# A graph attention kernel: GpSimd raises four columns to a power twice a group, between its gathers

### What is the reference?

```python
alpha = leaky_relu(a_src[src] + a_dst[dst] + a_edge, 0.2)      # edges x 8 heads
m = segment_max(alpha, dst)
ex = exp(alpha - m[dst])
alpha = ex / (segment_sum(ex, dst)[dst] + 1e-16)
msg = xp[src] * alpha[:, :, None]                              # edges x 8 x 32
out = segment_sum(msg, dst)
```

### Which lines change?

Behind the gathers of tiles 2 and 9 of each group GpSimd raises four columns of the constant tile row_iota to the power 0.5 (cst column 1) and writes them to a new tile, pause, which nothing reads. Each but the first waits on a semaphore of its own for the power before it. Both edge stages do it.

```diff
@@ edges, tiles and semaphores
         al = tmp("al", [P, P])
+        pause = tmp("pause", [P, 4])
...
-        names = ("idx", "rows0", "rows1", "rows2", "pieces", ...
+        names = ("idx", "rest", "rows0", "rows1", "rows2", "pieces", ...
@@ edges, GpSimd
         def _(pool):
+            cst = v["cst"]
             pool.sem_inc(s_on, 1)
...
                     nc.gpsimd.indirect_dma_start(
                         out=rows[:, (16 * g + k) % RT, :], out_offset=None, in_=table[0:NP],
                         in_offset=bass.IndirectOffsetOnAxis(ap=idx[:, g % 3, k:k + 1], axis=0)).then_inc(s[f"rows{g % 3}"], 16)
+                    if k in (2, 9):
+                        rests = 2 * g + (k == 9)
+                        if rests > 0:
+                            pool.wait_ge(s["rest"], rests)
+                        nc.gpsimd.tensor_tensor(pause[:], row_iota[:, 1:5], cst[:, 1:2].broadcast_to((P, 4)), ALU.pow
+                                                ).then_inc(s["rest"], 1)
```

More of the change, by code:

```diff
@@ L656, in edges @@
         ps_a, ps_b = (pb(f"e{layer}_ps_{n}", [P, 512], ctx) for n in "ab")
-        names = ("idx", "rows0", "rows1", "rows2", "pieces", "eattr0", "eattr1", "rel0", "rel1", "hotT", "part",
+        names = ("idx", "rest", "rows0", "rows1", "rows2", "pieces", "eattr0", "eattr1", "rel0", "rel1", "hotT", "part",
                  "scores", "leaky", "turned", "less", "ex", "prob", "probT", "msg", "sum", "window", "taken",
```

### What does the profiler show before the change?

The page is one execution under the profiler, slowest core; times in us unless marked ns, Lnnn a source line. Parts: engine busy times, 40 slices in busy tenths (PEclk is TensorE's granted clock), DMA queues, the critical chain, the costliest instruction groups (busy, mean ns, idle before and its releaser), DMA issues. The chain is left out here.

```text
span 2960.8 us, 57945 instructions
## 1 busy us (share of the span) xinstructions
PE 2310.1 (78%) x15613; PEld 1976.9 (67%) x15614; DVE 2136.3 (72%) x6397; ACT 1139.0 (38%) x3915; POOL 2017.1 (68%) x2267
## 2 busy tenths in 40 slices
PE   5568788887887888856878778778778868499897
PEld 4456676676676667635767767767667746388786
DVE  7368778777787788616777877778778867666565
ACT  4234444444444545522333333333333446322222
POOL 4577777777777776367777777777777646266665
PEclk9678888887888889867888888888888879699999
DMA  8755556655655554145666665665655525545442
GB/s 258 213 158 168 170 161 171 170 169 165 170 161 170 165 163 139 56 135 164 173 181 174 172 177 163 179 181 166 180 177 162 140 92 191 129 158 161 128 120 89
DMA packets 282288, 475.28 MB, mean 161 GB/s; under 512 B 69093, under 2 KB 191613, under 8 KB 282021
## 3 DMA queue, kind: packets, MB, share of 16 engines
q0 software_dynamic: 96816, 288.39, 34.5%
q1 hardware_dynamic: 120884, 137.12, 15.7%
q10 hardware_dynamic: 64320, 46.56, 4.9%
HBM read 398.19 MB, written 75.78 MB: 160 GB/s over the span
## 5 line engine op out<-in xcount | busy, mean ns | idle before, releaser
L708 POOL DMA_INDIRECT e_rows<-table,e_idx x1662 | 1579.5, 950 | 539.6 <-issue 355.0
L1103 PE MATMUL e_ps_sum<-e_hot,e_msg 128*128 128x128 f32 x6656 | 1049.0, 316 | 54.6 <-DVE e_msg L748 48.8
L1103 PEld LDWEIGHTS e_ps_sum<-e_hot,e_msg 128*128 128x128 f32 x6656 | 959.7, 224 | 133.8 <-DVE e_msg L748 94.7
L952 ACT ACTIVATE acc<-e_ps_sum 128x256 f32 x1664 | 639.9, 385 | 938.8 <-PE e_ps_sum L1103 729.3
L748 DVE TENSOR_TENSOR e_msg<-e_rows,e_ps_pr 128x256 f32<-128x256 f32 x1664 | 655.6, 411 | 19.3 <-PE e_ps_pr L1094 3.1
L1090 PE MATMUL e_ps_al<-ident,e_al 128*128 128x128 f32 x104 | 43.2, 415 | 381.3 <-DVE e_al L774 379.9
L755 DVE COPY e_idx<-src_sb 128x16 int32<-128x16 int32 x104 | 20.3, 199 | 393.4 <-DMA e_rows<-table,e_idx 393.2
L1083 PE MATMUL e_ps_al<-e_dst_score,e_hotT 128*128 x3328 | 286.6, 180 | 4.0 <-issue 0.7
L1090 PEld LDWEIGHTS e_ps_al<-ident,e_al 128*128 128x128 f32 x104 | 17.1, 165 | 400.5 <-DVE e_al L774 400.3
L723 DVE TENSOR_TENSOR e_hot<-e_ps_pr,rel 128x508 f32<-128x508 f32 x416 | 281.9, 678 | 0.0
L1083 PEld LDWEIGHTS e_ps_al<-e_dst_score,e_hotT 128*128 128x128 bf16 x3328 | 223.6, 100 | 70.8 <-issue 5.9
(11 more groups left out here) (371 smaller groups left out, 3530.4 us busy)
## 6 DMA issues: line engine op xcount, KB each, us to landing
e_relb<-rel_rows SPq DMA_DIRECT2D x104, 512.0 KB, 4.9
e_rows<-table,e_idx POOLq DMA_INDIRECT x1662
e_eattr<-in_edge_b SPq DMA_DIRECT2D x104, 128.0 KB, 5.0
e_xT<-turned_x ACTq DMA_DIRECT2D x100, 128.0 KB, 3.8
e_xr<-in_x ACTq DMA_DIRECT2D x100, 128.0 KB, 3.4
node<-l_row SPq DMA_DIRECT2D x25, 512.0 KB, 3.1
table<-t_row SPq DMA_DIRECT2D x25, 276.0 KB, 3.6
table<-j_row SPq DMA_DIRECT2D x25, 276.0 KB, 2.4
```

Source lines behind the costliest of these rows:

```text
L708: nc.gpsimd.indirect_dma_start(out=rows[:, (16 * g + k) % RT, :], out_offset=None, in_=table[0:NP], in_offset=bass.IndirectOffsetOnAxis(ap ...
L952: nc.scalar.activation(acc[:, :, bass.ds(at[k + e], P)], ps_sum[pair % 3][:, e], ACT.Copy).then_inc(s["window"], 1)
L1103: op = nc.tensor.matmul(ps_sum[pair % 3][:, e, a], msg[:, (16 * g + k + e) % RM, a * P:a * P + P], hot[:, (4 * g + k // 4) % RH, (k + e) % ...
```

### What were the times without the change?

| | |
|---|---|
| time, median of 3 runs | 2968.01 us (2962.93 to 2972.37) |
| profiled execution | 2963.75 us, span 2960.8 us |
| busy, PE | 2310.1 us (78%) |
| busy, DVE (VectorE) | 2136.3 us (72%) |
| busy, POOL (GpSimd) | 2017.1 us (68%) |
| busy, ACT (ScalarE) | 1139.0 us (38%) |
| first and last gather begin | 117.7 and 2355.0 us |
| 110 to 1230 us (first edge stage) | PE 885.89, DVE 846.27, POOL 802.13 us busy |
| 1330 to 2360 us (second edge stage) | PE 802.56, DVE 799.41, POOL 766.96 us busy |

### What was predicted before the run?

GpSimd's stream of gathers was taken to bound the kernel where the change acts. 208 powers at 1.15 us, 239 us, less some 27 us filled from longer gaps, add 212 us to 2968: 3180 us, range 3140 to 3230.

### Faster or slower?

The edit cost 6.3% of the run time.

The kernel takes 3156.23 us (3154.92 to 3159.25, 8 runs) against 2968.39 us (2962.91 to 2977.15, 8 runs): ratio 1.0632, interval 1.0618 to 1.0646, or 187.8 us more.

The account below looks back on a forecast made before the run.

Parts of the forecast that it names:

- That the gathers set the pace: Edge stages: GpSimd starts a gather every 1.25 us; VectorE idles 393 us over 98 groups until each group's last gather lands.
- The rival by which the messages and TensorE carry the group: Edge stages: powers vanish in GpSimd's idle time, kernel takes 2968 us; chance of staying within 0.3% given as 0.02.
- The end of the kernel behind the last gather: The tails, where all gathers are already issued, were to stay as they were.
- How much idle time was really spare: GpSimd before gathers: of 539.6 us idle, 499 us is fixed gap, leaving about 41 us, roughly 0.4 us a group.
- 27 of 41: GpSimd's longer gaps: some 27 us of the about 41 us above the fixed gap were to be filled by powers.
- That the power behind tile 9 meets none of them: GpSimd, late in a group: this power meets no longer gap, while the one behind tile 2 fills most of it.
- The duration of a power: GpSimd's added powers: about 0.16 us a column, so four columns take 1.04 to 1.11 us.
- What stands around a power: GpSimd's stream: 0 to 0.2 us of issue around each power, 208 x 1.15 us = 239 us in all.
- the forecast 212 us: Whole kernel: the predicted loss, 239 us for 208 powers less some 27 us filled from the longer gaps.

### Why was the prediction right, and which term was too large?

**The cause.** The kernel got slower by 187.8 us because the 208 powers stand in GpSimd's stream of gathers, which sets the pace of both edge stages. In the profiled executions the powers add 222.7 us, the gathers' own durations 22.6 us, and 48.1 us of idle time between gathers go away: 197.2 us, against 196.9 us of span. With a copy of the same four columns in place of each power the kernel took 2978.6 us against 2964.7 for the kernel before, so it is the duration of the power and not the interruption. With 238.2 us of added work on VectorE instead it took 2961.5 us, so added work cost time on the engine that sets the pace and none on one that waits for it.

**That the gathers set the pace: right.** The prediction read it from VectorE standing idle 393 us before its index copies until a group's gathers had landed. After the change that idle time is 580 us, 187 us more, which is the loss seen from VectorE. With sums put on VectorE and no powers it fell to 195 us at an unchanged time, which a mere reflection of VectorE's own pace would not have done. The rival by which the messages and TensorE carry the group, and the powers vanish in idle time of GpSimd, is thereby out: the kernel took 188 us longer, and TensorE's wait for VectorE's scores grew from 380 to 594 us. The end of the kernel behind the last gather stayed as forecast, 605.8 us before and 604.1 us after.

**How much idle time was really spare: right in kind, and the size in part by luck.** The prediction split the 539.6 us idle before the gathers into a fixed 0.30 us for each of 1662 gathers and some 41 us of real waits, of which about 27 us were to be filled. Only 26 of the 41 us were waits for a slot (174.2 us ended by a message, less 495 x 0.30); the rest is the first gather of each stage waiting 10 us for its indices, before and after alike, and gaps a little above 0.30 us. All 26 us were used up, so "27 of 41" met the number by two errors that cancel. The waits also lie at two gathers of a group, those of tiles 5 and 6, and not in one gap. Only the power behind tile 2 was said to meet them: alone it costs 87.2 us, the one behind tile 9 alone 105.9 us. That the power behind tile 9 meets none of them was too strict, as alone it left 18 of the 26 us.

**The duration of a power: right.** Four columns were to take 1.04 to 1.11 us, from 0.72 us for two columns and 8.32 us for fifty; they took 1.05 on the mean.

**What stands around a power: too large, and this is most of the 24 us between 3180 and 3156.** The prediction added the power to the stream with 0 to 0.2 us of issue around it, 1.15 us in all; no row gave a figure for this issue time. It overlaps instead with a part of the fixed gap: without a power 0.30 us lie between two gathers, with one 0.01 to 0.02 us ahead of it and 0.19 us behind it. From start to start the step grows by 0.95 us, less than the power's own 1.05 us, and the gather that follows is 0.07 us longer. That makes 1.02 us, or 208 x 0.13 = 27 us less than forecast. Against it stand about 8 us for which the prediction had no term: the gathers that don't follow a power are some 5 ns longer each, for a reason that stays open. By the profiled executions the loss is so 15 us below the forecast 212 us, and by the medians, which lie 9 us closer together, 24 us. The copy shows the overlap plainly: it takes 0.19 us and lengthens the step by 0.06 us. The Trainium skill, Perfetto Trace Analysis, section GPSIMD Engine Instruction, says that GpSimd's profiled durations don't compose and that its operations should be timed by the spacing of their starts. The trace agrees: by its duration a power is 1.05 us, and the spacing of the gathers on both sides of it grows by 0.95 us.

### What carries over to other kernels?

Find the engine that sets the pace by who waits for whom once a group, and take as spare only the part of its idle time that is above its fixed gap: here 1662 x 0.30 us looked like 499 us of room and took in about 0.1 us of each added power. Price an operation in such a stream by the step from start to start, with the gather that follows. Where in a group it stands matters when a wait follows close behind: 87 us against 106 us for the same 104 powers. Work that must be done somewhere goes to an engine that waits; VectorE took in 238 us at no cost in time.

### What did the runs show of the hardware?

- Another operation between two gathers on GpSimd takes the place of a part of the 0.30 us gap: with a copy of 0.20 us in between, the idle time was 0.00 us ahead of it and 0.16 us behind it, with a power of 1.05 us 0.02 and 0.19 us.
- The first gather behind another operation is longer than the rest: 1.02 us behind a power in place of 0.95, and 0.97 us behind a copy. Behind a power the second gather is longer too, 0.97 us.
- Over all gathers the median went from 946 to 953 ns with the powers, and was 946 ns with the copies. The gathers that stand directly behind a power, 208 x 0.07 = 15 us, are not all of the 22.6 us. With one power a group the gathers together grew by 15.6 us (tile 9) and 14.2 us (tile 2), also about twice what those behind a power account for. Why the others are a few ns longer was not tried and stays open.
